# Routing of a mixture's first half placed later in the stage before it, and its sends moved into the mixture

**Trace summary.** The page is one execution under the profiler, slowest core; times in us unless marked ns, Lnnn a source line. Parts: engine busy times, 40 slices in busy tenths (PEclk is TensorE's granted clock), DMA queues, the critical chain, the costliest instruction groups (busy, mean ns, idle before and its releaser), DMA issues. The chain is left out here.

```text
span 1298.4 us, 23672 instructions
## 1 busy us (share of the span) xinstructions
PE 1139.4 (88%) x7485; PEld 826.5 (64%) x7526; DVE 697.5 (54%) x1886; ACT 585.0 (45%) x1071; POOL 470.5 (36%) x906
## 2 busy tenths in 40 slices
PE   7799898999877876999999999999889677998991
PEld 4344444444344443889999999988556446997951
DVE  4766666767354643622323232339787755453647
ACT  3267677677755643222323232334243222555720
POOL 7445332231422322013333332302341575705456
PEclk9599999999988997999999999999999668998996
DMA  9900100000000006501111011132330125756633
GB/s 354 355 3 17 83 1 1 1 1 1 2 1 1 1 1 228 232 17 34 41 34 42 34 42 34 38 129 74 119 101 1 38 77 182 246 181 195 204 110 118
DMA packets 68127, 109.31 MB, mean 84 GB/s; under 512 B 7345, under 2 KB 54962, under 8 KB 65202
## 3 DMA queue, kind: packets, MB, share of 16 engines
q1 hardware_dynamic: 58130, 80.96, 18.2%
q0 software_dynamic: 9888, 27.01, 6.5%
HBM read 65.61 MB, written 42.34 MB: 83 GB/s over the span
## 5 line engine op out<-in xcount | busy, mean ns | idle before, releaser
L1451 ACT ACTIVATE f_work<-op_R,f_ub 128x128 f32<-128x128 f32 x312 | 89.2, 369 | 204.1 <-PE op_R L1791 204.1
L513 ACT ACTIVATE att_PT<-att_RB 128x1024 f32<-128x1024 f32 (+1 forms) x192 | 148.1, 808 | 66.0 <-PE att_RB L652 34.6
L558 DVE CUSTOM_DVE_ANT_0 att_junk<-att_RB,att_causal_q 128x128 f32<-128x128 f32 (+3 forms) x256 | 120.6, 488 | 52.9 <-PE att_RB L634 43.7
L1791 PEld LDWEIGHTS op_R<-f_work,f_xTf 128*128 128x128 f32 x1248 | 145.3, 192 | 3.9 <-DVE f_work L1581 2.0
L1791 PE MATMUL op_R<-f_work,f_xTf 128*128 128x128 f32 x1248 | 145.8, 275 | 1.5 <-DVE f_work L1581 1.5
L1800 PE MATMUL op_R<-wd_down,f_work 128*128 x624 | 141.1, 379 | 0.0
L634 PE MATMUL att_RB<-att_kT,att_qT 96*128 96x512 bf16 (+3 forms) x384 | 120.7, 351 | 20.3 <-DVE att_mx L558 6.6
L1800 PEld LDWEIGHTS op_R<-wd_down,f_work 128*128 128x128 f32 x624 | 115.5, 190 | 14.1
L1590 DVE COPY f_xTf<-wu_up 128x1024 f32 x78 | 54.1, 695 | 106.5 <-PE op_R L1791 98.8
L1394 POOL DMA_INDIRECT Yd<-f_work,f_inv x39 | 38.5, 987 | 196.3 <-DVE f_work L1600 196.3
L634 PEld LDWEIGHTS att_RB<-att_kT,att_qT 96*128 96x128 bf16 x384 | 34.4, 100 | 110.0 <-issue 38.8
(11 more groups left out here) (480 smaller groups left out, 2151.0 us busy)
## 6 DMA issues: line engine op xcount, KB each, us to landing
Xd<-g_zero SPq DMA_DIRECT2D x1, 12032.0 KB, 41.1
f_xin<-Xd SPq DMA_DIRECT2D x47, 256.0 KB
Yd<-f_yo SPq DMA_DIRECT2D x47, 256.0 KB
wu_up<-up_w SPq DMA_DIRECT2D x9, 1024.0 KB, 9.6
wd_down<-down_w SPq DMA_DIRECT2D x9, 1024.0 KB, 18.5
w_all<-w SPq DMA_DIRECT2D x6, 768.0 KB, 8.3
wd_down<-Yd SPq DMA_DIRECT2D x16, 256.0 KB, 5.3
w_all<-w SPq DMA_DIRECT2D x1, 2304.0 KB, 17.7
```

The costliest lines, as they stand in the source:

```text
L513: act.activation(buf[:, :, 0:w], ST[:, 2 * (k % 2):2 * (k % 2) + 2, 0:w], ACT.Exp, scale=float(HD) ** -0.5).then_inc(exp_done, 1)
L558: dve.tensor_tensor_reduce(junk[:, k % RING, 0:w], RB[:, bank, 0:w], G.causal_q[:, 512 - w:512], 1.0, LOWEST, ALU.add, ALU.max, to).then_i ...
L1451: last = act.activation(hT[:, u % 2, m, :], bank[:, UB + m // 4, (m % 4) * P:(m % 4 + 1) * P], ACT.Gelu, bias=ub[:, ds(e, 1), m])
L1791: mm = pe.matmul(bank[:, UB + n, P * m:P * (m + 1)], staged_up[:, kk, at:at + P], xT[:, u % 2, kk, :], start=(kk == 0), stop=(kk == KD - 1))
```

**Timings so far.**

- time, median of 3: 1298.01 us (1297.78 to 1298.56)
- profiled execution, its own time: 1300.81 us
- its span: 1298.4 us
- TensorE busy: 1139.4 us (88%)
- VectorE busy: 697.5 us (54%)
- ScalarE busy: 585.0 us (45%)
- GpSimd busy: 470.5 us (36%)
- mean granted TensorE clock: 0.941

**Reference program.**

```python
# layer 1, per quarter of 512 tokens in the kernel
xt = layernorm(x)                                # time mixing with the token before
K, V, R = (mix(xt, mk) @ Wk.T), (mix(xt, mv) @ Wv.T), sigmoid(mix(xt, mr) @ Wr.T)
S[t] = S[t-1] * decay + K[t]
y = (R * (S * first + K) * V) @ Wo.T
x = layernorm(x + (x + y))
x = layernorm(x + softmax(q(x) k(ctx).T * scale, masked) @ ctx)
# mixture 2
def _gate(x, w_gate):
    scores = sigmoid(x @ w_gate.T)
    sv = scores.reshape(T, G, E // G)
    group_scores = top_k(sv, 2)[0].sum(-1)
    top_groups = top_k(group_scores, TOPK_G)[1]
    ...
    _, idx = top_k(masked, TOPK)
    w = take_along_axis(scores, idx, axis=1)
    return w / (w.sum(-1, keepdims=True) + 1e-06), idx
out = layernorm(x + sum over the 4 chosen of w * swiglu_e(x) + swiglu_shared(x))
```

**Change tried.** In the list of steps, the gate product `lg` of the first half goes from behind ("v", 3, 1) to behind ("r", 3, 1), the choice `c` to behind ("y", 3, 1), the count `ct` and the placement `lc` to behind ("x4", 3, 1), and the first three sends to behind ("o", 3, 1). The other 29 sends are in the mixture's stage, where there were 19.

```diff
     put(("df", 1, 0), ("rc", 0, 0))
     put(("tx", 2, 1), ("tg", 0, 0), ("tg", 0, 1), ("tg", 1, 0), ("tg", 1, 1))
-    put(("v", 3, 1), ("lg", 0, 0), ("c", 0, 0), ("c", 0, 1), ("c", 0, 2), ("c", 0, 3))
-    put(("r", 3, 0), ("ct", 0, 0))
-    put(("r", 3, 1), ("lc", 0, 0), ("sx", 0, 3))
-    put(("y", 3, 1), ("sx", 3, 13))
+    put(("r", 3, 1), ("lg", 0, 0))
+    put(("y", 3, 1), ("c", 0, 0), ("c", 0, 1), ("c", 0, 2), ("c", 0, 3))
+    put(("x4", 3, 1), ("ct", 0, 0), ("lc", 0, 0))
+    put(("o", 3, 1), ("sx", 0, 3))
     return plan
...
-    SCATTERS, SENT = TH * K, 13
+    SCATTERS, SENT = TH * K, 3
```

**Effect.** New time over old: 1.0124, so slower.

The kernel after takes 1315.13 us (median of four runs, 1313.26 to 1316.77) against 1298.28 us for the kernel before beside it: ratio 1.0124, 95% interval 1.0105 to 1.0144. It is slower by 16 to 17 us; in a second set of runs the ratio was 1.0141 (1.0102 to 1.0180).

The account below looks back on a forecast made before the run. The prediction took GpSimd's sends ahead of mixture 2's expert loop as the bound: last send 17.1 us later, about 1 us back, so 1298.0 + 17.1 - 1.0 = 1314 us, range 1309 to 1318.

Parts of the forecast that it names:

- What sets the end: Mixture 2's expert loop waits for all 32 first-half sends landed and read back; TensorE, busy 167.33 of 174 us, recovers nothing.
- the handover: From the recurrent stage to the mixture's sends on GpSimd: about 2 us, to 1051.5.
- The price of a send: On GpSimd one send takes 1.40 us, so the last of 29 begins 39.3 us after the first, at 1090.8.
- The stage's end: End of the recurrent stage: GpSimd's last statistics still end near 1045.3, to within 2 us.
- the three sends: Sends left in the recurrent stage, behind GpSimd's last statistics: from 1045.3 to 1049.5, holding the stage's end.
- the placement filling VectorE's wait for the last scores: In the recurrent stage, placement fills that VectorE wait, while gate matmuls and choice stay in the chain; no size given.
- What comes back: Between the transposes and first up product, about 1 us of 3.58 returns, VectorE having placed the second half by then.
- The sum: Whole kernel: 1298.0 + 17.1 - 1.0 = 1314 us; chance of slower by over 0.2% 0.92.
- The strongest way to no loss: Routing hides behind waits, stage ends about 14 us sooner: about 1300 or 1298 us; chances faster 0.04, within 0.2% 0.04.

**Why the prediction was right, and where one of its terms was not.**

The forecast was 1314 us with 1309 to 1318, slower with a chance of 0.92. Measured were 1315.13 us against 1298.28.

**What sets the end.** It was said that the expert loop can't start before the 32 sends of the first half have landed and been read back, and that TensorE, busy 96% of the loop, takes no late start back. That holds. TensorE's wait for the first read grew from 7.40 to 21.22 us (2.73 to 18.45 in a second pair of traces), and the first expert product came 18.5 us later. The main cause is that ten more of GpSimd's sends stand behind the recurrent stage, ahead of the loop, and a run shows it: with only these ten moved into the mixture and the routing left in its old place, the kernel took 1305.34 us against 1294.76, 0.8% of the 1.2 to 1.4% that the whole change costs. The rest comes with the late routing: three sends stand ahead of the handover, and the stage itself ends later.

**The price of a send.** The forecast put 1.40 us between the starts of two sends; the kernel after has (1093.81 - 1054.79) / 28 = 1.394 us. Ten more of them behind the stage are 13.7 us in the two first traces.

**The stage's end.** It was said that GpSimd's last statistics in the stage stay where they were, within 2 us, and the three sends and the handover were put at 6.2 us from there, with the first of the 29 sends at 1051.5. It started at 1054.79. This is the term that was mis-sized: 3.3 us, or 4.1 counted from the same earlier transposes (those of the first half's gate input). Of the 4.1, 1.4 us are the handover, put at 2 us. In the kernel before, ScalarE's last instruction ends 1.95 us ahead of the first send (1046.45 to 1048.40), but GpSimd's own last one 3.07 us ahead of it (1045.33), and in the kernel after, where GpSimd arrives last, it is 3.39 us (1051.40 to 1054.79). The three sends are 0.4 us more than was said (4.57 us to the end of their last memset, for 4.2). The largest part is the stage itself, whose last statistics end 2.3 us later counted from those transposes. There the forecast had the placement filling VectorE's wait for the last scores, and it does (L2618 to L2631, 1030.52 to 1035.20, against scores that come at 1035.79). What it left out is TensorE's clock, and that is at least a part of it. The gate product now stands in its row ahead of the context and output products:

```profile
998.00:1004.30 6.30, 6.30 (x29) 3.72 (x27) 3.25 (x8) 1.93 (x3) 0.00 (x0) 1.00 0.00 0
1004.30:1010.50 6.20, 5.43 (x38) 4.93 (x36) 1.30 (x2) 3.01 (x5) 0.00 (x0) 0.70 0.00 0
1010.50:1020.00 9.50, 8.76 (x24) 6.41 (x24) 5.94 (x18) 2.18 (x4) 3.19 (x10) 0.66 0.00 1
```

These are stretches of the kernel after, with the granted clock third from the end: 1.00, then 0.70 and 0.66, a mix of its two levels of 1.2 and 2.4 GHz. In the kernel before the same two products ran in a stretch at 1.00:

```profile
1018.60:1026.70 8.10, 5.61 (x24) 4.34 (x24) 7.93 (x25) 1.40 (x3) 6.54 (x15) 1.00 0.14 49
```

The eight context products took 3.75 us for 1.96, at a granted clock of 0.50, and the sixteen output products 5.10 us for 3.72; VectorE waited 6.49 us for the first of the context products and 1.35 us for the output products. In a second trace of the kernel after the clock fell later, and the stage ended sooner:

```profile
1011.99 3.57 PE L2461 MATMUL op_R<-wu_up,rx_aT 64*128 64x256 f32 x8 [0.77 <-ACT rx_aT L2268]
...
1048.29 0.20 POOL L2208 TENSOR_TENSOR rx_shift<-rx_shift,rx_rstd 128x2 f32<-128x2 f32 x1
```

Its gate product ran wholly at 1.00 (3.64 us for 4.57), the context product started 15.3 us after the transposes (at 996.72 in this trace) and not 16.6, and the last statistics ended 1.1 us later than in the kernel before and not 2.3. So 1.2 of the 2.3 us hang on where the clock fell. In this trace too VectorE waits for the output products, 1.69 us, which it does not in the first trace of the kernel before (0.27 us in its second); that the lower clock makes the other 1.1 us as well is argued from this wait and not shown by a run. Ahead of the fall in the first trace TensorE was busy through the whole of the first stretch, so nothing here shows what made the clock fall. The Trainium skill, TensorE: Matmul & The Clock Gate, section "Part 1: The HAM clock gate (the "warmup" mystery)", describes a clock gate that holds TensorE at the lower of these levels until it has been kept busy; that the context products took nearly twice the time (3.75 us for 1.96) at 0.50 of the full clock agrees with two levels.

**What comes back.** About 1 us was expected between the transposes and the first product, because VectorE would have placed the second half by then. It was 1.7 us (3.58 before, 1.86 after), for that reason: the placement ended at 1089.29, ten us ahead of the read (five in the second trace). The product itself ran 2.62 us for 3.68, as the granted clock rose to 1.00 while it ran and stayed at 0.50 through the whole of it in the kernel before.

**The sum.** Counted from the first half's transposes: the stage 2.3 us later, three sends in front of the handover 4.9, ten more sends 13.7, the way from the last send to the first product 1.6 shorter, together 19.3 us at the first product. At the end it is 14.9 us in the spans of the two first traces and 20.5 in those of a second pair, around the 16 to 18 us that the ratios 1.0124 and 1.0141 stand for. The forecast of 16 us had the start of the sends 3 us too early, and the first product came 19.3 and 18.4 us later in the two pairs; that it met the median within 1.2 us owes something to luck, the spread between executions.

**The strongest way to no loss.** The forecast named one way to end not slower: the routing hides wholly behind waits, and the stage ends about 14 us sooner. It ended 1.5 us later by the trace: VectorE still does the choice of the experts (1020.91 to 1029.3) with TensorE waiting, 10.20 us ahead of the count:

```profile
1029.46 0.59 PE L2655 MATMUL op_R<-r_hot,r_upper 128*128 128x128 bf16 x4 [10.20 <-DVE r_hot L2610]
```

**Place and count of the sends.** What costs is how late GpSimd gets through its row of sends, and so which of them stand in its idle time, not the number on either side of the stage's end. With the routing late, no send in the stage gave 1.0140 of the kernel before, three behind the last statistics gave 1.0124 and 1.0141, and six in GpSimd's idle time right behind the placement gave 1.0085. On one chip, six took 1305.27 us and none 1312.43. GpSimd of the kernel after waits 21.5 us for VectorE's statistics with the positions ready for the last 8 of them:

```profile
1043.58 0.22 POOL L2202 TENSOR_SCALAR rx_rstd<-rx_mv 128x2 f32<-128x2 f32 x1 [21.48 <-DVE rx_mv L2291]
```

**What to carry to other kernels.**

Where an engine has a fixed row of sends ahead of work that must have all of them, that work starts no sooner than the time the row begins plus its length. So count what is moved behind a handover at its price per send, and start the row as soon as its addresses are there, in the engine's own gaps. At a handover, read each engine's own time from its last instruction to its first in the next stage (here 2.3 to 2.6 us on GpSimd, and 0.75 us more to its first send), since the engine that arrives last can change. Here, ahead of a loop that keeps TensorE 97% busy, the late start was paid in full, within the few us by which executions differ.

**What the runs showed of the hardware.**

- A send by indirect DMA of 128 rows of 1 KB takes GpSimd 0.96 to 0.97 us in most cases. The next one does not start at once: 0.30 us pass when nothing stands between them, and 0.41 with a memset of 128 x 16 there that takes 0.13.
- Some of VectorE's instructions came late while GpSimd was sending; that the sends hold them is not shown by a run of its own. In the one trace of the kernel after without the memsets between its sends, the eight FIND_INDEX8 steps, 0.14 us apart in the kernel after, came up to 2.1 us apart, and the CAST, the comparison and the scan behind them waited 4.98, 3.27 and 5.98 us. The scan of the second half waits in every trace (7.38 us in the kernel before, 9.29 and 13.07 in two traces of the kernel after); in the kernel after it started 6.8 us after TensorE's count (1077.8 to 1084.61). The Trainium skill, SBUF — State Buffer, section "Who interferes with whom", says of VectorE in its two-port modes and GpSimd: "Whoever issues first gets the shared pair for the whole instruction; the other **fully blocks** (not throttle)." The wait of the CAST is as long as about five sends of 0.96 us, so one send that blocks it would not account for it; whether this rule is at work here is not shown. The 12.65 us of TensorE for VectorE's product, which had ended at 1085.01 while TensorE began at 1091.40, and the waits of the scan, which reads one operand from PSUM, are not explained either; what held them was not found out.
- With the memsets this is off the path or nearly so (TensorE's first expert product waited 1.65 us for VectorE in the kernel before, and not at all in the kernel after). Without them it was on it, 4.15 us, and the kernel was no faster: 1.0160 of the kernel before against 1.0141 for the kernel after.
